# Activation tables loaded by hand, and the running sums moved ahead of the projection and of the convolution

## The diff under test

```diff
+def load_table(act, silu):
+    if silu:
+        act.preload_act_table(ACT.Silu)
+    else:
+        act.preload_act_table_set("natural_log_exp_and_others")
...
                     betas(third)
+                    running_of(third)
                 if second is not None:
                     convolve(second)
                 rows_known(first + 1)
-                if third is not None:
-                    running_of(third)
                 if second is not None:
                     gate_logits(second)
...
         def _(act):
+            load_table(act, False)
             act.wait_ge(consts.sem, consts.count(9))
...
                 root_of_variance(first)
                 if second is not None:
+                    load_table(act, True)
                     silu_of(second)
+                    load_table(act, False)
...
                 if second is not None:
                     w_of(second)
-                project(first)
                 if third is not None:
                     running_sums(third)
+                project(first)
                 if second is not None:
                     logits_of(second)
...
+            load_table(act, False)
             for i in range(4):
                 grams_of(0, i // 2, i % 2)
...
+            load_table(act, False)
             root_of(0)
             rows_T(0)
+            load_table(act, True)
             with act.Fori(0, B) as it:
                 for t in range(NHT):
...
                     if t == 1:
+                        load_table(act, False)
                         root_of(it + 1)
                         wait(act, it, router, 6)
                         act.activation(gx[:], ge[:], ACT.Exp).then_inc(gexp.sem, 1)
+                        load_table(act, True)
...
+            load_table(act, True)
             rows_T(0)
             silu_of(0)
             rows_T(1)
```

## The computation

```python
h = tok(x)                              # 4 tables, each projected to 256, masked, summed, * 16
u = layernorm(h)
q, k, v = u @ Wq, u @ Wk, u @ Wv
w = silu(causal_conv3(u @ wA @ wB)); w = w * rsqrt(sum(w*w) + 1e-12)    # per head
beta = 2 * sigmoid(u @ beta_w)
g = log_sigmoid(u @ g_w + g_b)
q, k = rmsnorm(q) * qnorm_w, rmsnorm(k) * knorm_w
G = cumsum(g)                           # the running sums, over the tokens
A = solve_triangular(tril(w w^T * beta, -1) + I, tril(w k^T, -1))
S = q k^T - tril(q w^T) @ (beta * A)
P = softmax(causal(S * scale + G_i - G_j))
h = h + (P @ v) @ Wo
u = layernorm(h)
gate = u @ Wg.T + routing_bias; weights = softmax over the top 4
h = h + swiglu_shared(u) + sum_e weights_e * swiglu_e(u)   # swiglu: (silu(u W1) * (u W2)) W3
```

## The kernel as it stood

| | |
|---|---|
| time, median of 3 runs | 2984.81 us (2972.68 to 2988.82) |
| time of the profiled execution | 2983.62 us |
| its span | 2981.9 us |
| PE busy | 2578.8 us, 86% |
| ScalarE (ACT) busy | 1006.5 us, 34%, x2181 |
| VectorE (DVE) busy | 1380.2 us, 46% |
| table loads, each 1283 ns: first part | lines 427 x18, 441 x18, 484 x17, 431 x16, 447 x16, 452 x1 |
| table loads: attention | line 1447 x8 |
| table loads: router | lines 1868 x32, 1852 x17, 1855 x17 |

### Its profile

The page is one execution under the profiler, slowest core; times in us unless marked ns, Lnnn a source line. Parts: engine busy times, 40 slices in busy tenths (PEclk is TensorE's granted clock), DMA queues, the critical chain, the costliest instruction groups (busy, mean ns, idle before and its releaser), DMA issues. The chain is left out here.

```text
span 2981.9 us, 83562 instructions
## 1 busy us (share of the span) xinstructions
PE 2578.8 (86%) x28894; PEld 2027.8 (68%) x28895; DVE 1380.2 (46%) x3807; ACT 1006.5 (34%) x2181; POOL 1182.7 (40%) x1210
## 2 busy tenths in 40 slices
PE   5787782788889889888599987999999999999996
PEld 3555552677777767767477775777777777777774
DVE  3555556666657666666444444222222222222221
ACT  3666561344434444444343342221122112211221
POOL 4444342444445344444233333333333333333332
PEclk9989885889979889898799897999999999999998
DMA  2333236544545455464522332121112111211123
GB/s 48 102 99 100 93 102 126 119 96 103 113 90 111 95 114 101 98 121 88 142 85 88 99 96 69 30 33 32 33 32 33 32 33 32 33 32 33 32 33 79
DMA packets 435405, 225.99 MB, mean 76 GB/s; under 512 B 284955, under 2 KB 417520, under 8 KB 433090
## 3 DMA queue, kind: packets, MB, share of 16 engines
q1 hardware_dynamic: 399618, 180.35, 24.3%
q0 software_dynamic: 35584, 42.43, 9.2%
HBM read 138.94 MB, written 87.95 MB: 76 GB/s over the span
## 5 line engine op out<-in xcount | busy, mean ns | idle before, releaser
L2006 PE MATMUL pD<-W,hT 114*128 x1620 | 374.3, 381 | 6.3 <-DVE hT L2062 6.3
L2006 PEld LDWEIGHTS pD<-W,hT 114*128 114x128 f32 x1620 | 308.9, 191 | 68.7 <-issue 6.6
L1989 PE MATMUL pH<-W,xT 128*128 x1080 | 333.7, 451 | 1.3 <-ACT xT L2089 1.3
L1989 PE MATMUL pV<-W,xT 128*128 x1080 | 332.0, 450 | 0.0
L2094 ACT ACTIVATE sl<-pH 128x682 f32<-128x682 f32 x135 | 100.0, 741 | 616.5 <-PE pH L1989 616.5
L1436 ACT ACTIVATE Ps<-pS,nm 128x224 f32<-128x224 f32 (+7 forms) x512 | 167.1, 378 | 397.9 <-DVE nm L1281 397.9
L1989 PEld LDWEIGHTS pH<-W,xT 128*128 128x128 f32 x1080 | 205.2, 190 | 89.0 <-issue 3.4
L1159 PE MATMUL pS<-KS,Qh 64*64 64x32 f32 (+7 forms) x2048 | 216.1, 320 | 46.2 <-issue 46.1
L1989 PEld LDWEIGHTS pV<-W,xT 128*128 128x128 f32 x1080 | 194.3, 190 | 78.6
L1958 POOL DMA_INDIRECT sum_scratch<-y,sidx x135 | 215.0, 1593 | 70.5 <-issue 70.5
L2062 DVE COPY hT<-pT 114x256 f32<-114x256 f32 x135 | 57.4, 425 | 342.7 <-PE pT L1998 342.7
(11 more groups left out here) (282 smaller groups left out, 5384.0 us busy)
## 6 DMA issues: line engine op xcount, KB each, us to landing
heads_scratch<-FT SPq DMA_DIRECT2D x16, 1536.0 KB, 5.1
Fs<-heads_scratch SPq DMA_DIRECT2D x36, 512.0 KB, 5.5
W<-in_w SPq DMA_DIRECT2D x16, 684.0 KB
Fw<-heads_scratch SPq DMA_DIRECT2D x19, 512.0 KB, 5.0
xt_scratch<-NPs SPq DMA_DIRECT2D x72, 128.0 KB, 3.0
lane_M<-xt_scratch SPq DMA_DIRECT2D x18, 512.0 KB, 5.5
Qb<-heads_scratch SPq DMA_DIRECT2D x72, 128.0 KB, 4.9
Wb<-heads_scratch SPq DMA_DIRECT2D x72, 128.0 KB, 4.6
```

The costliest lines, as they stand in the source:

```text
L1989: last = mm(bank[:, i, 0:HH], xT[:, c, :], W12[:, DS(e, 1), c, m, i * HH:(i + 1) * HH].rearrange("p o n -> p (o n)"), start=(c == 0), stop ...
L2006: last = mm(pD[:, 0:D], hT[:, t, :], W3[:, DS(e, 1), t, :].rearrange("p o n -> p (o n)"), start=(t == 0), stop=(t == NHT - 1))
```

## Expected

The prediction took TensorE to bound the kernel, so loads count only where it waits. Its terms, 11.5 + 3 + 20 + 9, some 43 us, led from 2984.8 to about 2942 us, 2922 to 2962 in 8 of 10 cases.

## Measured

The edit saved 2.6% of the run time.

The changed kernel takes 2899.73 us (median of 4 runs, 2896.92 to 2911.45) against 2978.93 us for the kernel before in the same runs. The ratio is 0.9738, with a 95% interval of 0.9699 to 0.9777: 79 us faster, nearly twice the 43 us that were forecast. The profiled execution took 2911.45 us, the slowest of the four, against 2983.62 us in the profile before.

The account below looks back on a forecast made before the run.

Parts of the forecast that it names:

- the first part's order: First part: running sums and their copy moved ahead remove the gate logits' wait of 0.72 us, 16 steps, 11.5 us.
- 20 us for the router: Router: removing the 1.28 us load between logarithm and exponential shortens TensorE's wait of 2.13 us, 16 times, about 20 us.
- The 9 us for attention: Attention's loop heads: eight loads become one; TensorE waited 31.5 us, 7 times; a load each, about 9 us.
- The exponential's load in the first part: First part: it delays scaling and convolution, but the projection waits for the embeddings' copy whatever the load does; no saving.
- The 3 us for the filling of the loop: First part, fill of the loop, where nothing hides the loads: may give 3 us more.
- The rival, a lower clock from fewer gaps: TensorE: clock 2% below mean 0.911 over 2579 us busy costs 52 us, giving 2994 us; slower had chance 0.02.

## Review

### Why the prediction had the direction and missed the size

The main cause of the outcome is two waits of TensorE, one in the first part and one in the router, and in the router the half clock that followed the wait. From its first to its last transposes the first part got shorter by 40.7 us and the router by 44.1 us, while attention happened to take 16.8 us longer in that profile. The prediction had 43 us in all (2942 us, with 2922 to 2962 as its range); measured were 79 us, 2899.7 us, outside the range. Two terms of its sum were too small: 11.5 us for the first part's order, where the reordering alone gave 35.0 us, and 20 us for the router, where it put nothing for the clock and the stage gave 44.1 us. The 9 us for attention didn't show.

**The running sums moved ahead: right wait, mis-sized term.** The prediction took the wait of TensorE's gate logits for VectorE's copy of the sums from one step, 0.72 us, times 16 steps, 11.5 us. With the reordering alone the first part fell by 35.0 us, from 409.3 to 374.3. The step that had been read was one of three of the 16 whose projection ran mostly at half clock and stood in front of the wait (4.55 us for 12 passes that take 2.86 us at full clock), and the slow projection covered 1.7 us of the wait. In eight other steps the projection was fast and the wait 2.4 us. The list of TensorE's waits before pointed that way: 28.5 us in 16 waits, 1.8 us each on average. With TensorE's gaps filled by extra products, so that its clock was held at 0.97 to 0.98 on both sides, the first part took 394.7 us before and 354.1 us after the change: 40.6 us, and 2.4 us times 16 is 38 us of it. So in the first part nearly all of the gain is the wait. The clock dropped there too, but in these single profiles it cost about as much before (409.3 against 394.7 us) as after (368.6 against 354.1).

**The exponential's load in the first part: judged hidden, and it wasn't.** The prediction said that it doesn't count, since the projection waits for something else. But the load delays the scaling, so the convolution, so the copy of the sums behind it, for which the logits wait. With the tables loaded by hand and the old order kept, the first part was 15.8 us shorter and that wait 18.0 us in total, not 28.5; VectorE's wait for the roots behind that load, 9.9 us in total before, was gone. The chain had been followed only to the next instruction of TensorE. Most of this gain and the reordering's are the same: alone they gave 15.8 and 35.0 us, together 40.7. The 3 us for the filling of the loop were about right: the first transposes came 2.3 us earlier (35.4 against 37.7 us).

**The load between logarithm and exponential in the router: its own size right, what it sets off missed.** The prediction gave it 16 times 1.28 us, about 20 us. TensorE's wait for the normalized rows fell from 39.4 to 18.5 us, 20.9 us, of which 19.6 us lie inside the stage. But the stage fell by 44.1 us. TensorE's busy time in it fell by 27.0 us for the same work (321.15 to 294.12 us). With a single load of 1.28 us put back at that place in the changed kernel the stage took 359.9 us again, and the granted clock in it was 0.88 instead of 0.96. With all loads as before, but TensorE given 4 products to do while it waits, the stage took 334.2 us with a clock of 0.97: 25 us of the 44 are the clock. After a wait of some 2 us the products behind it had run at 1.2 GHz, so that 24 passes of the down projection took 7.68 us in one iteration and 5.45 us after the change. The Trainium skill, in "TensorE: Matmul & The Clock Gate", section "What's actually happening", says that a gate passes half or all of the clock's pulses by how busy the engine has been of late; these rows agree, with 1.2 and 2.4 GHz as the two levels and a higher clock once the gap was shorter or filled. The same page of the Trainium skill, section "Terms", gives the cost of the half clock as half of the time spent at it. By the stage's mean clocks that time went from about 79 to about 25 us, which by that rule is 27 us, an estimate beside the 25.0 us of the filled gaps and the 26.6 us of the load put back.

**The loads at attention's loop heads: no saving seen.** The prediction counted 9 us for the eight loads. TensorE's wait behind them fell by 3.4 us (31.5 to 28.1). In the profiles with these loads attention took 917.9, 935.1, 923.8 and 911.1 us, without them 934.7, 915.7, 932.0 and 925.6 us: means of 922.0 and 927.0. A spread of 24 us among executions with the same code hides 3 or 9 us either way. That the wait was counted was no proof that the load made it: most of it is still there. What sets attention's time in one execution or another stays open.

**The rival, a lower clock from fewer gaps,** was the clock's effect with the wrong sign. The mean granted clock rose from 0.911 to 0.917 from one profiled run to the other, and was 0.925 or 0.926 in the three other runs of the changed kernel. The prediction priced the clock as a risk only, though in its own profile the granted clock was below full speed in every stage with gaps.

The Trainium skill, "ScalarE: Activation LUTs", section "What ACT_TABLE_LOAD costs", gives about 1.28 us for the load, and a drain of about 1.38 us beside it. The first figure agrees with the trace (1283 ns each). The second doesn't show: from the start of the router's logarithm to the start of its exponential it was 1.59 us with the load between them and 0.31 us without, so the switch cost 1.28 us. The measurement decides.

### What to carry to other kernels

Size a wait from its total over all steps, and look at the granted clock of the one step that is read: a neighbour that ran at half clock can hide most of a wait. Even the total can be short for the same reason: it was 28.5 us, and the reordering alone gave 35.0. A removed wait of TensorE may be worth twice its length where the clock falls behind it; filling the gap with products that nobody needs separates the two, as it leaves the wait and gives back only the clock. An engine off the path has to be followed through its own list to the next thing that somebody waits for, not only to its first reader.

### What the runs showed of the hardware

Work added to TensorE made a kernel faster: 19 extra products of 128 columns in a step of the first part and 4 of 256 columns in every router iteration brought the kernel before to 0.9862 (0.9803 to 0.9922) of its time.

A wait doesn't bring the half clock every time. In the kernel before, the router's iterations after the first two took between 20.3 and 24.0 us, behind waits of 1.5 to 2.3 us: three of them, behind waits of 1.7 to 1.8 us, ran at full clock throughout, and the one behind the shortest wait, 1.5 us, took 23.7 us with part of it at half clock. In the changed kernel eleven steps of the first part ran at full clock throughout with the gaps of the later ones, which took 23.6 to 23.8 us with half clock in their middle. A step of 30.6 us stood between the two. What chooses between these courses isn't settled by the runs.

Loading the set that is held already costs as much as another: a redundant load, put between logarithm and exponential in each router iteration, took 1.28 us each time.
